# Row factors for four tiles at once, row scales on one engine, and six early tiles on GpSimd, in a fused mixer kernel

## The chip, the cores and the metric

The kernel runs on one core of a Trainium2 chip. The metric is the device time of one execution in microseconds. It computes one layer in float32 over 8 sequences of 2,048 rows of 512 numbers, that is 128 tiles of 128 rows.

The engines are named as in the profile: PE is TensorE, DVE is VectorE, ACT is ScalarE, POOL is GpSimd, SP is SyncE, which here issues nearly all DMAs.

## The reference, cut to what matters

```python
xn = (x - mean(x)) / sqrt(var(x) + 1e-5)              # per row
# recurrence over the rows of a sequence, per column
new_state = xt + state * d;  prev = the state before row t
v = (xn * mix_v + prev * (1 - mix_v)) @ Wv.T
r = sigmoid((xn * mix_r + prev * (1 - mix_r)) @ Wr.T)
s = r * (v @ Wo.T)
# int8 product: rows scaled by max|xn| / 127, columns of rhs by theirs
g = silu((round(xn / lhs_scale) @ round(rhs / rhs_scale)) * lhs_scale * rhs_scale)
out = x + s * g
```

`lhs_scale` is `max(max|xn|, 1e-12) / 127` for each row. The number 1e-12 is held in an extra column of `xn`.

## The kernel before, in words

The five engines each run a list of instructions of their own, in order, tied by semaphores. The work is a software pipeline over slots: slot `u` holds for every engine its part of several tiles. In slot `u` an engine finishes tile `u`, multiplies tile `u + 1`, makes integers for tile `u + 2`, scales rows of tile `u + 4`, takes the row maximum of tile `u + 6`, normalises tile `u + 10` and takes the row statistics of tile `u + 12`. `of(n, k)` names the slot in which tile `n` is `k` tiles ahead. The slots −1 to 2 are written out, then a loop on the chip runs 16 slots a turn (`each_slot`), and the last slots are written out again. `fill()` is what each engine does before slot −1, mostly the weights' preparation.

Four tiles make a group (`GT = 4`). The columns are cut into four chunks of 128. In slot `u` one chunk of one group is mixed: the recurrence is a scan along 512 rows of a chunk. TensorE needs all four chunks of a group before the group's first tile, so in every fourth slot.

What one slot does, per engine, in its order:

- DVE: `product_back` (the integer product times its scales), `row_sums` (bn_stats of tile `u + 12`), `scan`, `mix_r_in`, `mix_v_in`, `row_moments` (the aggregation of bn_stats), `row_maximum`, `lower_half_v` (v_lo), `gate_v`, and every second slot `row_inverses`.
- ACT: two scaled copies W of the turned rows, the sigmoid of the integer product, the integers, `normalise` (xn), the sigmoid of R, the upper halves r_hi and v_hi, its part of `halves`, every second slot `row_scales` (lscale), and y.
- POOL: two products into `gate`, r_lo, its part of `halves`, the addition into `x_sb`, and every second slot the row factors of two tiles: vpe (variance plus eps), rstd (to the power −0.5), mrs and nmr.
- PE: three float16 products for each of four chunks for R, the same for VO, and four for F, in all 28 a slot.
- SP: the rows' way through DRAM. `halves` is stored (`split_rows`), and read back transposed into xT. ACT's first W of a group waits for the group's four tiles.

The semaphores that the change touches: `bn_part` counts bn_stats, `stats_done` the aggregations, `rstd_done` the finished sets of factors, `xn_done` normalised tiles, and `lscale_done` ACT's row scales.

Of the kernel before, what the change touches and what calls it, by code (L numbers as in the profile page):

```python
# [29 lines left out]
ALU = mybir.AluOpType  # L30
# [12 lines left out]
def mixer_kernel(nc, x, time_decay, mix_k, mix_v, mix_r, Wk, Wv, Wr, Wo, rhs, out):  # L43
# [15 lines left out]
    with ExitStack() as ctx:  # L59
# [21 lines left out]
        lscale = sb("lscale", [P, GS, GT])  # L81
# [90 lines left out]
        bn_part, stats_done = sem("bn_part"), sem("stats_done")  # L172
        rstd_step, rstd_done = sem("rstd_step"), sem("rstd_done")
        xn_done, amax_done, lscale_done, linv_done = sem("xn_done"), sem("amax_done"), sem("lscale_done"), sem("linv_done")
# [17 lines left out]
        def each_slot(eng, slot):  # L192
# [8 lines left out]
            for u in range((B - 1) * SEQ + 3, NT):  # L201
                slot(u, u)
# [25 lines left out]
        def pairs(u, r, ahead):  # L228

            return (u + ahead) // 2 if isinstance(u, int) else (u - r) // 2 + (r + ahead) // 2  # L230

# [32 lines left out]
        def _(sp):  # L264
# [11 lines left out]
            def store_halves(t):  # L276
                g = t // GT
                sp.wait_ge(act_split, t - 2 * GT + 1)
# [62 lines left out]
        def _(pe):  # L341
# [14 lines left out]
            def turn_chunk(u, r):  # L356
                c = (r + 6) % GT
                g = ((r + 6) // GT) % 2
                wait(pe, xn_done, u + 6 - c + GT)
# [116 lines left out]
        def _(act):  # L476
# [87 lines left out]
            def split_upper(u, r):  # L564
                first = 1 if r % 2 == 1 else 2
                wait(act, xn_done, u + 11)
# [12 lines left out]
            def slot(u, r):  # L579
# [9 lines left out]
                if live(u, 10):  # L589
                    normalise(u, r)  # L590
# [5 lines left out]
                for v, q in split_tiles(u, r):  # L596
                    split_upper(v, q)
                if live(u, 6):
                    row_scales(u, r)
# [3 lines left out]
            def fill():  # L603
# [6 lines left out]
                row_scales(*of(1, 6))  # L610
# [11 lines left out]
                normalise(*of(4, 10))  # L622
# [7 lines left out]
                normalise(*of(5, 10))  # L630
# [6 lines left out]
                row_scales(*of(3, 6))  # L637
# [3 lines left out]
                normalise(*of(6, 10))  # L641
# [5 lines left out]
                normalise(*of(7, 10))  # L647
# [6 lines left out]
                act.copy(rscale[:, :], F_ps[:, :]).then_inc(rscale_ready, 1)  # L654
                upper_wvo(3)
                normalise(*of(8, 10))
# [6 lines left out]
        def _(dve):  # L663
# [96 lines left out]
            def row_sums(u, r):  # L760
                ring, p = (r + 12) % RING, (r + 12) % 2
# [282 lines left out]
```

## Time and profile before

| what | value |
|---|---|
| median of 3 runs | 834.27 us (833.5 to 835.04) |
| the profiled execution | 833.85 us |
| its span, first to last instruction | 831.8 us |
| mean granted TensorE clock | 0.998 of full speed |
| PE busy | 808.6 us, 97% of the span |
| DVE busy | 779.2 us, 94% |
| ACT busy | 779.0 us, 94% |
| POOL busy | 760.6 us, 91% |

The time of an execution is about 2 us more than the span. Busy times of neighbouring instructions overlap at their ends, so the distance from one start to the next says more than a duration. In the chain of work that ended last, POOL has 54% of the span, DMA 15% and PE 10%. An engine's idle time costs only where someone waits for it.

### The profile page before, as it was taken

To read this page: it belongs to the slowest core of one execution; us is meant where nothing else is said; L and a number is where in the kernel's file an instruction comes from. 1 tells how busy PE (TensorE), PEld (TensorE's weight loads), DVE (VectorE), ACT (ScalarE), POOL (GpSimd) and SP (SyncE) were. 2 spreads that over 40 slices of the span, in tenths; PEclk is the share of its full clock that TensorE was granted. 3 is DMA by queue.
4 is the path that set the end of the run, shared out by engine and by line. 5 is a ranking of instruction groups with operands and counts; after the bars stand their busy time and mean duration, and the time that the engine had idled before them with its cause. 6 is when DMAs were issued, how large, how long until landed. Compare 5 with 4: busy or idle time off the path is not lost.

```text
span 831.8 us, 14504 instructions
## 1 busy us (share of the span) xinstructions
PE 808.6 (97%) x3709; PEld 366.2 (44%) x3709; DVE 779.2 (94%) x1258; ACT 779.0 (94%) x1360; POOL 760.6 (91%) x900
## 2 busy tenths in 40 slices
PE   3999999999999999999999999999999999999998
PEld 3544444444444444444444444444444444444444
DVE  7989999999999999999999999999999999999973
ACT  6989999999999999999999999999999999999862
POOL 2669999999999999999999999999999999999885
PEclk9999999999999999999999999999999999999999
DMA  9247877877777777767777777777777777776421
GB/s 323 70 116 187 177 198 191 188 194 194 196 189 194 196 189 195 197 184 198 200 194 190 189 202 186 199 197 192 191 191 201 188 196 194 188 191 159 127 72 56
DMA packets 252802, 151.34 MB, mean 182 GB/s; under 512 B 202460, under 2 KB 202728, under 8 KB 252776
## 3 DMA queue, kind: packets, MB, share of 16 engines
q1 hardware_dynamic: 252752, 151.05, 68.5%
q8 instruction: 8, 0.13, 0.1%
q14 instruction: 18, 0.15, 0.1%
q10 hardware_dynamic: 24, 0.01, 0.0%
HBM read 37.75 MB, written 65.01 MB: 124 GB/s over the span
## 4 chain that ended last, share of the span: by engine, by line
POOL 54%; DMA 15%; issue 14%; PE 10%; ACT 5%; SPq 1%; DVE 1%; POOLq 1%; ACTq 0%; DVEq 0%
POOL gate L981 14%; POOL gate L985 12%; POOL r_lo L935 11%; DMA xT<-split_rows 8%; DMA split_rows<-halves 6%; POOL x_sb L996 6%; POOL halves L975 4%; POOL rstd L957 4%; ACT gate L573 1%; PE R_ps L427 1%; PE R_ps L429 1%; PE R_ps L428 1%; PE VO_ps L429 1%; PE F_ps L441 1%; PE VO_ps L428 1%
## 5 line engine op out<-in xcount | busy, mean ns | idle before, releaser
L427 PE MATMUL R_ps<-wr_hi,r_hi 128*128 128x512 f16 x512 | 194.0, 379 | 5.4 <-ACT gate L577 2.4
L429 PE MATMUL R_ps<-wr_hi,r_lo 128*128 128x512 f16 x512 | 194.0, 379 | 0.0
L428 PE MATMUL R_ps<-wr_lo,r_hi 128*128 128x512 f16 x512 | 194.0, 379 | 0.0
L427 PE MATMUL VO_ps<-wvo_hi,v_hi 128*128 128x512 f16 x512 | 193.6, 378 | 0.3 <-DVE gate L816 0.2
L428 PE MATMUL VO_ps<-wvo_lo,v_hi 128*128 128x512 f16 x512 | 193.6, 378 | 0.0
L429 PE MATMUL VO_ps<-wvo_hi,v_lo 128*128 128x512 f16 x512 | 193.6, 378 | 0.0
L985 POOL TENSOR_TENSOR gate<-gate 128x512 f32<-128x512 f32 x127 | 162.0, 1276 | 18.2
L981 POOL TENSOR_TENSOR gate<-gate 128x512 f32<-128x512 f32 x127 | 161.9, 1275 | 16.9 <-ACT gate L573 15.9
L996 POOL TENSOR_TENSOR x_sb<-x_sb,gate 128x512 f32<-128x512 f32 x127 | 162.0, 1275 | 0.3
L736 DVE TENSOR_TENSOR_SCAN state<-XT,state,xT 128x512 f32<-128x512 f32 x120 | 153.4, 1279 | 6.1 <-ACT W L521 5.6
L935 POOL TENSOR_TENSOR r_lo<-r,r_hi 128x512 f16<-128x512 f32 x128 | 148.7, 1161 | 9.8 <-ACT r_hi L526 9.8
L441 PE MATMUL F_ps<-wq,qT 128*128 128x512 bf16 x508 | 130.4, 379 | 0.0
L542 ACT ACTIVATE xn<-x_sb,nmr,rstd 128x512 f32<-128x512 f32 x128 | 104.2, 816 | 10.9 <-POOL nmr L966 5.8
L816 DVE SCALAR_TENSOR_TENSOR gate<-VO_ps,wback,gate 128x512 f32<-128x512 f32 x127 | 94.3, 743 | 13.7 <-PE VO_ps L429 13.7
L744 DVE SCALAR_TENSOR_TENSOR r<-state,bmix,W 128x512 f32<-128x512 f32 x128 | 95.7, 748 | 11.6 <-DVE state L736 1.3
L792 DVE SCALAR_TENSOR_TENSOR gate<-F_ps,lscale,rscale 128x512 f32<-128x512 f32 x127 | 93.6, 737 | 0.2
L758 DVE TENSOR_TENSOR v_lo<-Y_ps,v_hi 128x512 f16<-128x512 f32 x124 | 85.8, 692 | 7.8 <-ACT v_hi L532 2.4
L752 DVE SCALAR_TENSOR_TENSOR Y_ps<-state,bmix,W 128x512 f32<-128x512 f32 x124 | 92.9, 750 | 0.0
L549 ACT ACTIVATE y<-xn,linv 128x512 int16<-128x512 f32 x128 | 91.9, 718 | 0.0
L766 DVE BATCH_NORM_STATS2 bn<-x_sb 128x6 f32<-128x512 f32 x128 | 87.5, 683 | 3.9 <-DMA x_sb<-in_L_attn_x_dram 3.8
L573 ACT ACTIVATE gate<-gate 128x512 f32<-128x512 f32 x128 | 79.1, 618 | 12.8 <-DVE gate L792 12.7
L516 ACT ACTIVATE W<-xT,amix 128x512 f32<-128x512 f32 x120 | 82.0, 683 | 8.4 <-DMA xT<-split_rows 7.4
(130 smaller groups left out, 1241.3 us busy)
## 6 DMA issues: line engine op xcount, KB each, us to landing
x_sb<-in_L_attn_x_dram SPq DMA_DIRECT2D x128, 256.0 KB, 2.8
out_dram<-x_sb SPq DMA_DIRECT2D x127, 256.0 KB, 2.5
split_rows<-halves SPq DMA_DIRECT2D x120, 256.0 KB, 2.2
yT<-y SPq DMA_TRANSPOSE x128, 2.4
xT<-split_rows SPq DMA_TRANSPOSE x120, 3.3
gate<-in_L_attn_Wo_dram SPq DMA_DIRECT2D x1, 1024.0 KB, 8.1
state<-in_L_attn_Wv_dram SPq DMA_DIRECT2D x1, 1024.0 KB, 10.6
gate<-in_L_attn_Wr_dram SPq DMA_DIRECT2D x1, 1024.0 KB, 12.7
```

The costliest lines, as they stand in the source:

```text
L427: pe.matmul(bank[:, out], hi[:, g, c, cols], w_hi[:, c, out], start=(c == 0), stop=False)
L428: pe.matmul(bank[:, out], hi[:, g, c, cols], w_lo[:, c, out], start=False, stop=False)
L429: last = pe.matmul(bank[:, out], lo[:, g, c, cols], w_hi[:, c, out], start=False, stop=(c == HC - 1))
L441: last = pe.matmul(bank[:, :], qT[:, (r + 1) % GT, c * P:(c + 1) * P], wq[:, c, :], start=(c == 0), stop=(c == HC - 1))
L542: act.activation(xn[:, g * GT + j, 0:H], x_sb[:, ring, :], ACT.Identity, bias=nmr[:, g, j:j + 1], scale=rstd[:, g, j:j + 1]).then_inc(xn_d ...
L736: dve.tensor_tensor_scan(state[:, c, k + 1:k + GTOK + 1], rate[:, c:c + 1].to_broadcast([P, GTOK]), turned(u, r), state[:, c, k:k + 1], AL ...
L744: dve.scalar_tensor_tensor(out=r32[:, p, :], in0=state[:, c, k:k + GTOK], scalar=bmix[:, 1, c:c + 1], in1=tr_ps[:, :], op0=ALU.mult, op1=A ...
L816: dve.scalar_tensor_tensor(out=p2[:, (r + 1) % 2, :], in0=VO_ps[:, :], scalar=wback[:, 0:1], in1=sr[:, (r + 1) % 2, :], op0=ALU.mult, op1= ...
L935: pool.tensor_tensor(r_lo[:, g, c, :], r32[:, p, :], r_hi[:, g, c, :], ALU.subtract).then_inc(r_lo_done, 1)
L981: pool.tensor_tensor(sf[:, r % 2, :], sf[:, r % 2, :], f1[:, r % 2, :], ALU.mult).then_inc(silu_done, 1)
L985: pool.tensor_tensor(sf[:, r % 2, :], sf[:, r % 2, :], p2[:, r % 2, :], ALU.mult).then_inc(prod_done, 1)
L996: pool.tensor_tensor(x_sb[:, r % RING, :], x_sb[:, r % RING, :], sf[:, r % 2, :], ALU.add).then_inc(out_done, 1)
```

## The change

It does five things.

1. POOL normalises tiles 4 to 9 in place of ACT, and copies the halves of tiles 8 and 9 alone. A semaphore `xn_pooled` counts them.
2. POOL takes row factors for four tiles at once, in every fourth slot, once the fill is over. The statistics run 14 tiles ahead instead of 12; slots −1 to 1 take two tiles each.
3. In DVE's slot the wait for `bn_part` stands ahead of the scan instead of behind it, and `row_moments` comes right after the scan.
4. The row scales are DVE's: the reciprocal of the maximum, then a product with 127. ACT's `row_scales` is gone; the 1/127 of the product's way back is in `rscale`.
5. The loop on the chip has six turns instead of seven; 16 more slots are written out.

```diff
-            with eng.Fori(0, B - 1) as b:
+            with eng.Fori(0, B - 2) as b:
...
             def normalise(u, r):
                 j, g, ring = (r + 10) % GT, ((r + 10) // GT) % 2, (r + 10) % RING
-                wait(act, rstd_done, pairs(u, r, 10) + 1)
+                if isinstance(u, int) and u + 10 < 12:
+                    act.wait_ge(rstd_done, (u + 10) // 2 + 1)
+                else:
+                    wait(act, rstd_done, groups(u, r, 10) + 4)
...
-            def row_scales(u, r):
-                ja, ga, gs = (r + 6) % GT, ((r + 6) // GT) % 2, ((r + 6) // GT) % GS
-                if ja % 2 == 1:
-                    wait(act, amax_done, u + 7)
-                    act.activation(lscale[:, gs, ja - 1:ja + 1], amax[:, ga, ja - 1:ja + 1], ACT.Copy,
-                                   scale=1.0 / INT8_MAX).then_inc(lscale_done, 1)
...
             def row_inverses(u, r):
+                ja, ga, gs = (r + 6) % GT, ((r + 6) // GT) % 2, ((r + 6) // GT) % GS
+                if ja % 2 == 1:
+                    wait(dve, amax_done, u + 7)
+                    dve.reciprocal(arec[:, gs, ja - 1:ja + 1], amax[:, ga, ja - 1:ja + 1]).then_inc(arec_done, 1)
+
+            def row_steps(u, r):
                 ja, gs = (r + 6) % GT, ((r + 6) // GT) % GS
                 if ja % 2 == 1:
-                    wait(dve, lscale_done, pairs(u, r, 6) + 1)
-                    dve.reciprocal(linv[:, gs, ja - 1:ja + 1], lscale[:, gs, ja - 1:ja + 1]).then_inc(linv_done, 1)
+                    wait(dve, arec_done, pairs(u, r, 6) + 1)
+                    dve.scalar_tensor_tensor(out=linv[:, gs, ja - 1:ja + 1], in0=arec[:, gs, ja - 1:ja + 1], scalar=INT8_MAX,
+                                             in1=arec[:, gs, ja - 1:ja + 1], op0=ALU.mult, op1=ALU.max).then_inc(linv_done, 1)
...
-                if live(u, 12):
+                for t in two_tiles(u):
+                    row_sums(*of(t, 14))
+                if live(u, 14) and not two_tiles(u):
                     row_sums(u, r)
+                    wait(dve, bn_part, u + 15)
                 if live(u, 5):
                     scan(u, r)
-                if live(u, 12):
-                    wait(dve, bn_part, u + 13)
+                for t in two_tiles(u):
+                    row_moments(*of(t, 14))
+                if live(u, 14) and not two_tiles(u):
+                    row_moments(u, r)
                 if live(u, 5):
                     mix_r_in(u, r)
                     mix_v_in(u, r)
-                if live(u, 12):
-                    row_moments(u, r)
...
+            def factors_of(u, r):
+
+                t = (r + 14) % GT
+                if isinstance(u, int) and u + 14 < 12:
+                    return slice(t - 1, t + 1), (u + 14) // 2
+                return slice(0, GT), groups(u, r, 14) + 3
...
+            def normalise(t):
+                j, g = t % GT, (t // GT) % 2
+                pool.wait_ge(rstd_done, t // 2 + 1)
+                pool.tensor_scalar(xn[:, t % (2 * GT), 0:H], x_sb[:, t, :], rstd[:, g, j:j + 1], nmr[:, g, j:j + 1],
+                                   ALU.mult, ALU.add).then_inc(xn_pooled, 1)
+
+            def first_rows():
+
+                for t in range(2 * GT, 10):
+                    normalise(t)
+                    pool.wait_ge(xn_pooled, t + 1 - GT)
+                    pool.tensor_copy(row_halves(t - 10, 0, HC), row_bits(t - 10, 0, HC)).then_inc(pool_split, 1)
```

How DVE's list stands in one slot inside the loop, before. The first row is `row_sums`; the register instruction computes a value to wait for. The words in brackets are the semaphores for which an instruction waits.

```order
146 L766 BN_STATS bn<-x_sb 128x6 [waits x_loaded1]
147 L736 SCALAR_TENSOR_TENSOR state<-XT,state,xT 128x512 [waits tmix_done]
148 L260 REGISTER_ALU
149 L744 SCALAR_TENSOR_TENSOR r<-state,bmix,W 128x512 [waits r_lo_done,scan_done,bn_part]
150 L752 SCALAR_TENSOR_TENSOR Y_ps<-state,bmix,W 128x512 [waits v_lo_done]
151 L771 BN_AGGR mv<-bn 128x2
152 L260 REGISTER_ALU
153 L776 TENSOR_REDUCE amax<-xn 128x1 [waits xn_done]
154 L758 TENSOR_TENSOR v_lo<-Y_ps,v_hi 128x512 [waits v_hi_done]
```

The same engine and the same place in the changed kernel, one slot and the head of the next (its line numbers are its own).

```order
140 L759 BN_STATS bn<-x_sb 128x6 [waits x_loaded2]
141 L264 REGISTER_ALU
142 L729 SCALAR_TENSOR_TENSOR state<-XT,state,xT 128x512 [waits tmix_done,bn_part]
143 L764 BN_AGGR mv<-bn 128x2
144 L737 SCALAR_TENSOR_TENSOR r<-state,bmix,W 128x512 [waits r_lo_done,scan_done]
145 L745 SCALAR_TENSOR_TENSOR Y_ps<-state,bmix,W 128x512 [waits v_lo_done]
...
151 L759 BN_STATS bn<-x_sb 128x6 [waits x_loaded3]
152 L264 REGISTER_ALU
153 L264 REGISTER_ALU [waits bn_part]
154 L729 SCALAR_TENSOR_TENSOR state<-XT,state,xT 128x512 [waits tmix_done]
```

The wait for `bn_part` has gone from mix_r to the scan, and the aggregation from behind mix_v to behind the scan. In five of the loop's 16 slots the wait stands on a register instruction, as in the last rows.

POOL's list after its fill's last set of factors, before: r_lo of slot −1, the halves of tiles 8 and 9 in two copies, and slot 0's first product into `gate`.

```order
40 L935 TENSOR_TENSOR r_lo<-r,r_hi 128x512 [waits r_hi_done]
41 L950 TENSOR_TENSOR vpe<-mv,eps 128x2 [waits stats_done]
42 L975 COPY halves<-xn 128x2x256
43 L975 COPY halves<-xn 128x2x128
44 L957 TENSOR_TENSOR rstd<-vpe,neg_half 128x2 [waits rstd_step]
...
47 L981 TENSOR_TENSOR gate<-gate 128x512 [waits sf_done]
```

The same place in the changed kernel.

```order
42 L1034 TENSOR_SCALAR xn<-x_sb,rstd,nmr 128x512 [waits rstd_done]
43 L1042 COPY halves<-xn 128x1024 [waits xn_pooled]
44 L1034 TENSOR_SCALAR xn<-x_sb,rstd,nmr 128x512 [waits rstd_done]
45 L1042 COPY halves<-xn 128x1024 [waits xn_pooled]
46 L949 TENSOR_TENSOR r_lo<-r,r_hi 128x512 [waits r_hi_done]
47 L970 TENSOR_TENSOR vpe<-mv,eps 128x2 [waits stats_done]
48 L976 TENSOR_TENSOR rstd<-vpe,neg_half 128x2 [waits rstd_step]
...
51 L1013 TENSOR_TENSOR gate<-gate 128x512 [waits sf_done]
```

Two normalisations have come in, and the copies are whole (1,024 numbers a partition).

## Rows read from the trace of the kernel before

**Rows 1.** Timeline of PE, mid loop; start us, us, engine, line, operation.

```profile
407.81 0.38 PE L427 MATMUL R_ps<-wr_hi,r_hi 128*128 128x512 f16 x1
...
413.86 0.38 PE L427 MATMUL R_ps<-wr_hi,r_hi 128*128 128x512 f16 x1
```

**Rows 2.** Timeline of POOL, a slot with factors and one without.

```profile
405.37 1.27 POOL L981 TENSOR_TENSOR gate<-gate 128x512 f32<-128x512 f32 x1
...
409.63 0.70 POOL L957 TENSOR_TENSOR rstd<-vpe,neg_half 128x2 f32<-128x2 f32 x1
...
411.95 1.28 POOL L981 TENSOR_TENSOR gate<-gate 128x512 f32<-128x512 f32 x1
...
417.69 1.27 POOL L981 TENSOR_TENSOR gate<-gate 128x512 f32<-128x512 f32 x1
```

**Rows 3.** Timeline of DVE, one slot mid loop.

```profile
403.57 0.74 DVE L792 SCALAR_TENSOR_TENSOR gate<-F_ps,lscale,rscale 128x512 f32<-128x512 f32 x1
404.23 0.68 DVE L766 BATCH_NORM_STATS2 bn<-x_sb 128x6 f32<-128x512 f32 x1
404.83 1.26 DVE L736 TENSOR_TENSOR_SCAN state<-XT,state,xT 128x512 f32<-128x512 f32 x1
406.19 0.75 DVE L744 SCALAR_TENSOR_TENSOR r<-state,bmix,W 128x512 f32<-128x512 f32 x1
406.85 0.75 DVE L752 SCALAR_TENSOR_TENSOR Y_ps<-state,bmix,W 128x512 f32<-128x512 f32 x1
407.51 0.17 DVE L771 BATCH_NORM_AGGREGATE mv<-bn 128x2 f32<-128x6 f32 x1
...
408.25 0.69 DVE L758 TENSOR_TENSOR v_lo<-Y_ps,v_hi 128x512 f16<-128x512 f32 x1
408.86 0.74 DVE L816 SCALAR_TENSOR_TENSOR gate<-VO_ps,wback,gate 128x512 f32<-128x512 f32 x1
409.52 0.15 DVE L783 RECIPROCAL linv<-lscale 128x2 f32<-128x2 f32 x1
409.59 0.73 DVE L792 SCALAR_TENSOR_TENSOR gate<-F_ps,lscale,rscale 128x512 f32<-128x512 f32 x1
```

**Rows 4.** Timeline of ACT and DVE in the slot after that.

```profile
412.03 0.82 ACT L542 ACTIVATE xn<-x_sb,nmr,rstd 128x512 f32<-128x512 f32 x1
...
412.93 0.75 DVE L752 SCALAR_TENSOR_TENSOR Y_ps<-state,bmix,W 128x512 f32<-128x512 f32 x1
...
414.44 0.69 DVE L758 TENSOR_TENSOR v_lo<-Y_ps,v_hi 128x512 f16<-128x512 f32 x1
```

**Rows 5.** Timeline of DVE in slot 3 and slot 114; in brackets idle before.

```profile
73.10 1.28 DVE L736 TENSOR_TENSOR_SCAN state<-XT,state,xT 128x512 f32<-128x512 f32 x1 [1.01 <-ACT W L521]
74.58 0.75 DVE L744 SCALAR_TENSOR_TENSOR r<-state,bmix,W 128x512 f32<-128x512 f32 x1 [0.19 <-DVE state L736]
...
752.56 1.28 DVE L736 TENSOR_TENSOR_SCAN state<-XT,state,xT 128x512 f32<-128x512 f32 x1
```

**Rows 6.** Timeline of DVE in a late slot, past the last statistics.

```profile
776.61 1.28 DVE L736 TENSOR_TENSOR_SCAN state<-XT,state,xT 128x512 f32<-128x512 f32 x1 [0.57 <-ACT W L521]
777.93 0.75 DVE L744 SCALAR_TENSOR_TENSOR r<-state,bmix,W 128x512 f32<-128x512 f32 x1
778.59 0.75 DVE L752 SCALAR_TENSOR_TENSOR Y_ps<-state,bmix,W 128x512 f32<-128x512 f32 x1
...
779.99 0.69 DVE L758 TENSOR_TENSOR v_lo<-Y_ps,v_hi 128x512 f16<-128x512 f32 x1
```

**Rows 7.** Timeline of DVE in the fill; L686 waits for L685, L687 for nothing.

```profile
9.19 0.20 DVE L685 RECIPROCAL cpow<-cinv 128x8 f32<-128x8 f32 x1
9.43 0.17 DVE L686 TENSOR_TENSOR amix<-mixtd,cpow 128x8 f32<-128x8 f32 x1
9.51 0.16 DVE L687 TENSOR_TENSOR bmix<-omix,cpow 128x8 f32<-128x8 f32 x1
```

**Rows 8.** Timeline of ACT at the end of its fill, tile 8.

```profile
45.51 0.81 ACT L542 ACTIVATE xn<-x_sb,nmr,rstd 128x512 f32<-128x512 f32 x1 [3.23 <-POOL nmr L966]
```

More of the change, by code:

```diff
@@ L80, in mixer_kernel @@
         amax = sb("amax", [P, 2, GT])
-        lscale = sb("lscale", [P, GS, GT])
+        arec = sb("arec", [P, GS, GT])
         linv = sb("linv", [P, GS, GT])
@@ L197, in each_slot @@
                 slot(u, u)
-            with eng.Fori(0, B - 1) as b:
+            with eng.Fori(0, B - 2) as b:
                 for r in range(3, SEQ + 3):
                     slot(b * SEQ + r, r)
-            for u in range((B - 1) * SEQ + 3, NT):
+            for u in range((B - 2) * SEQ + 3, NT):
                 slot(u, u)
@@ L230, in pairs, with pooled @@
             return (u + ahead) // 2 if isinstance(u, int) else (u - r) // 2 + (r + ahead) // 2
+        def pooled(t):
+            return isinstance(t, int) and GT <= t < 10
         def by_dma(u, r, ahead):
@@ L277, in store_halves @@
                 g = t // GT
-                sp.wait_ge(act_split, t - 2 * GT + 1)
+                if not pooled(t):
+                    sp.wait_ge(act_split, t - 9)
                 sp.wait_ge(pool_split, t - 2 * GT + 1)
@@ L358, in turn_chunk @@
                 g = ((r + 6) // GT) % 2
-                wait(pe, xn_done, u + 6 - c + GT)
+                pe.wait_ge(xn_pooled if g == 1 else xn_done, GT)
                 wait(pe, scan_done, u + 5)
@@ L588, in slot @@
                     integers(u, r)
-                if live(u, 10):
+                own = live(u, 10) and not pooled(u + 10)
+                if own:
                     normalise(u, r)
@@ L595, in slot @@
                     upper_v(u, r)
[L596 to L599, printed above, removed]
+                if own:
+                    split_upper(u, r)
                 if live(u, 4):
@@ L889, in fill @@
                 row_inverses(*of(1, 6))
+                row_steps(*of(1, 6))
                 fold_maxima(1)
@@ L975, in split_lower, with add_rows @@
                 pool.tensor_copy(row_halves(r, 0, first), row_bits(r, 0, first)).then_inc(pool_split, 1)
+            def add_rows(u, r):
+                wait(pool, prod_done, u + 1)
+                pool.tensor_tensor(x_sb[:, r % RING, :], x_sb[:, r % RING, :], sf[:, r % 2, :], ALU.add).then_inc(out_done, 1)
             def slot(u, r):
+                if isinstance(u, int) and u == -1:
+                    first_rows()
+                    lower_r(u, r)
+                    row_factors(*of(11, 14))
+                    return
+                factors = live(u, 14) and r % GT == 1
                 if live(u, 0) and not ending(u):
@@ L981, in slot @@
                     pool.tensor_tensor(sf[:, r % 2, :], sf[:, r % 2, :], f1[:, r % 2, :], ALU.mult).then_inc(silu_done, 1)
-                if live(u, 0) and not ending(u):
                     wait(pool, p2_done, u + 1)
@@ L987, in slot @@
                     lower_r(u, r)
[L988 removed]
+                if factors:
                     row_variances(u, r)
[L990 to L992 removed]
+                if live(u, 10):
+                    split_lower(u, r)
+                if factors:
                     row_roots(u, r)
                 if live(u, 0) and not ending(u):
[L995 to L997 removed]
+                    add_rows(u, r)
+                if factors:
                     row_shifts(u, r)
[L1000 to L1004 removed]
+                    row_biases(u, r)
+            def normalise(t):
[8 more added lines that the diff above has]
+                    pool.tensor_copy(row_halves(t - 10, 0, HC), row_bits(t - 10, 0, HC)).then_inc(pool_split, 1)
+            def fill():
+                row_factors(*of(1, 14))
+                row_factors(*of(3, 14))
+                row_factors(*of(5, 14))
+                normalise(4)
+                normalise(5)
+                row_factors(*of(7, 14))
+                normalise(6)
+                normalise(7)
                 lower_r(*of(0, 5))
```

129 lines of the change are left out of this document (60 added, 69 removed).

## The prediction

> **What bounds the kernel now.** I read the timeline of the middle of the loop first, engine by engine, and then the places where an order or a wait differs: the last slots, the first slots, the fill. A slot is the work on one tile of 128 rows; four slots make a group, since TensorE can begin a group's first tile only with all four chunks of the mixed rows.
>
> TensorE issues 28 products of 512 columns in a slot, at the full granted clock. From one slot's first product to the next is 413.86 − 407.81 = 6.05 us [rows 1]. That is the floor: 24.20 us in four slots.
>
> GpSimd (POOL) needs 411.95 − 405.37 = 6.58 us for a slot with row factors and 417.69 − 411.95 = 5.74 us for one without [rows 2], together 12.32 us, over TensorE's 12.10. So POOL is late, and what it hands on is late. The reader should see where that arrives: on VectorE (DVE). DVE's scan stands at 73.10 in slot 3 and at 752.56 in slot 114 [rows 5], which makes 679.46 / 111 = 6.12 us a slot, 0.07 over TensorE's floor. Its own least slot is the sum of its start-to-start distances there: product_back 0.66, bn_stats 0.60, scan 1.36, mix_r 0.66, mix_v to v_lo 1.40, v_lo 0.61, gate 0.66, and a reciprocal of 0.07 every second slot: 5.95 + 0.035 = 5.985 us. The other 0.135 us are waits for others, as here: mix_v to v_lo is 414.44 − 412.93 = 1.51 instead of 1.40 [rows 4], since ScalarE (ACT) began its xn only at 412.03, when POOL's factors came.
>
> So DVE, TensorE and POOL lie within 2% of one another. The question is not what POOL saves, but what DVE needs after the change.
>
> **The change, part by part.**
>
> *POOL's factors, four columns at once.* A four-slot round loses one of its two sets. A set costs the difference of the two slots, about 0.8 to 1.0 us [rows 2]. Against that, the power runs over four columns instead of two. Its step of 0.70 us for two columns [rows 2] is the only row; growth x lies between nothing and 0.67. I take 0.35, the middle, because no other width stands in the trace. POOL's round of 24.64 us falls to about 24.64 − 0.9 + 0.35 = 24.1 at most, and lower where it no longer waits. POOL stops being the bound.
>
> *xn and its factors.* Today every even slot's v_lo is late by 0.11 us [rows 3, 4]. After the change only one slot in four waits for fresh factors, and these come x later. Against this stand DVE's longer slot (below, some 0.15 us) and POOL beginning its slot on time. I put the remaining lateness at x − 0.27, so 0.08 us in four slots; bounds 0 and 0.40.
>
> *bn_stats, then its own wait, then the scan.* This is the term that decides. Before, bn_part was waited for behind the scan, where it was long met; bn_stats to scan is 404.83 − 404.23 = 0.60 us, less than bn_stats' own 0.68 [rows 3]. Now the scan waits for bn_stats to be complete. What does a wait for the engine's own last result cost? A scan of 1.28 us is followed by mix_r after 777.93 − 776.61 = 1.32 [rows 6]: duration plus 0.04. A reciprocal of 0.20 is followed by an operation that waits for it after 9.43 − 9.19 = 0.24, while one of 0.17 is followed by one that does not wait after 9.51 − 9.43 = 0.08 [rows 7]. So bn_stats will take 0.68 + 0.04 = 0.72 instead of 0.60: +0.12 us in each slot.
>
> The Trainium skill, page VectorE: DVE Perf Modes, section "The DRAIN you can't avoid", says otherwise for a chain of copies: eight with a semaphore after each took as long as eight with one at the end, "the semaphore costs nothing extra here". The small operations disagree [rows 7]. By the rule the 0.12 would be 0; that is the first rival.
>
> *One wait fewer at mix_r.* It loses its third semaphore. With three it follows the scan by 1.36 [rows 3], with two by 1.32 [rows 6]: −0.04. In the loop's listing five of 16 slots have the wait for bn_part on a register instruction of its own ahead of the scan. The like of it today is the slot after the branch, where scan to mix_r is 74.58 − 73.10 = 1.48 [rows 5], 0.12 more than 1.36. So +0.12 × 5/16 = +0.04 a slot in the loop.
>
> *The aggregation moves between scan and mix_r.* There it lies under the scan's drain and costs nothing. But it saves nothing either: mix_v to v_lo is 1.40 with the aggregation in between [rows 3] and 779.99 − 778.59 = 1.40 in the last slots, which have none [rows 6]. v_lo waits for ACT's v_hi, and v_hi for mix_v.
>
> *Row scales on DVE.* One more small operation every second slot, 0.08 us [rows 7]; bounds 0.07 (the reciprocal [rows 3]) and 0.15. ACT loses its lscale. ACT had room and gives the room to nobody.
>
> *DVE's sum.* 0.66 + 0.72 + 1.32 + 0.66 + 1.40 + 0.61 + 0.66 = 6.03; the two small operations 0.15 / 2 = 0.075; the split waits 0.04; late factors 0.08 / 4 = 0.02. Together 6.16 us, against 6.12 now and TensorE's 6.05. DVE becomes the bound by itself, where before it was held up to 6.12 by POOL. Over 111 slots: +4.4 us. The 15 slots that now stand written out behind the shorter loop have no split waits: −0.6.
>
> *The start.* ACT waits 3.23 us before xn of tile 8 at 45.51 [rows 8], since POOL is late with its factors. Tiles 8 and 9 go to POOL, and ACT goes on at once. POOL pays: two normalisations and two whole copies before slot 0. The nearest row for the first is 1.27 us, a product of 512 columns [rows 2]; the copies have no row of their size, and I put them at 1 us each as an estimate. That is 4.5 us on POOL where 3.23 are won on ACT. POOL had waited for ACT there, so not all is lost, and the next gate is the scan of slot 3, which waited 1.01 us for ACT [rows 5]. Bounds are 0 and 3.2; I take half, −1.6. The normalisations of tiles 4 to 7 leave ACT in the fill, but TensorE is busy with the weights' products there until its first slot; I give nothing for them, and it costs nothing, since POOL waited.
>
> *Sum.* The profiled execution took 833.85 us with a span of 831.8; the median of the runs is 834.27, so 0.4 above. 833.85 + 4.4 − 0.6 − 1.6 = 836.05. I forecast 836.1 us: slightly slower.
>
> **The rivals.**
>
> 1. *The own wait costs nothing* (faster). Then DVE's slot is 6.16 − 0.12 − 0.04 = 6.00, under TensorE's 6.05, and TensorE sets the pace. 111 × (6.05 − 6.12) − 1.6 = −9.4: 824.5 us, up to 828 with odd waits for the transposes left. The small operations [rows 7] and the scan's 1.32 [rows 6] speak against it. It decides once the wait costs under 0.08 instead of 0.12: then DVE's slot is below today's 6.12. This is also what the page's rule would give. Chance 0.20.
> 2. *Both small terms fall well.* The power doesn't grow with its columns (−0.02 a slot), and the start gives its whole 3.2: 836.05 − 2.2 − 1.6 = 832.2 us. With one of the two it is 834. Speaks for it: ACT's wait of 3.23 is whole on record. Against: POOL's added 4.5 us. Chance 0.25, half of it within 0.2% of today.
> 3. *The power costs by the column* (slower still). With x = 0.67 the late factors cost 0.40 in four slots instead of 0.08, +0.08 a slot, +8.9 us: 845 us. Chance 0.13.
>
> My own forecast, DVE as the bound with 834.5 to 841, gets 0.42.
>
> **How the numbers follow.** No change means within 0.2% of 834.27, which is 832.6 to 835.9 and about what three such runs can tell. Slower: 0.13 for the third rival, 0.32 of my own case's 0.42, 0.05 of the second rival's 0.25, in all 0.50. Same: 0.10 of my own case and 0.07 of the second rival, 0.17. Faster: 0.20 for the first rival and the second's other 0.13, 0.33. The range has to hold 8 in 10: from 827, so that it takes in the upper part of the first rival, to 844, just short of the third's full price. The likeliest case's own range is 834.5 to 841.
>
> **What the changed profile would show.** If I am right: bn_stats to scan is 0.72 us in nearly every slot; DVE's idle ahead of v_lo stays; scan to scan is 6.14 to 6.18 in the loop and about 6.12 in the written-out slots; POOL waits for ACT's sigmoid in most slots, over 30 us in all; TensorE stalls some 0.4 us at each group's first tile; the scan of slot 3 stands near 71.5. If bn_stats to scan is still 0.60 to 0.65, the first rival holds. The power's mean over four columns decides the third: 0.70 is x = 0, 1.4 is its full price. I would be wrong, too, if DVE found its wait hidden under one for ACT's W that it has anyhow, or if the longer written-out part cost the engines their instructions in time.

## The result, and the profile after

The changed kernel is slower: 877.34 us median (872.3 to 878.27, 4 runs) against 833.88 (832.53 to 835.04, 4 runs), a ratio of 1.0509 with an interval of 1.0465 to 1.0553. The forecast was 836.1 us with 844 as its upper bound, so the direction was right and the size missed by 41 us.

The page of the changed kernel: engines with busy us, share of the span and instructions, and the chain of work that ended last.

```profile
span 876.4 us, 14179 instructions
...
PE 819.6 (94%) x3645; PEld 356.7 (41%) x3709; DVE 813.8 (93%) x1322; ACT 774.6 (88%) x1288; POOL 746.2 (85%) x790
...
POOL 21%; DMA 20%; DVE 19%; issue 15%; ACT 12%; PE 9%; SPq 3%; ACTq 0%; DVEq 0%; POOLq 0%
```

The span grew by 44.6 us. ACT and POOL are less busy than before, as intended; DVE is busy for 34.6 us more (813.8 against 779.2), with 1,322 instructions where the kernel before has 1,258. Something of DVE's has become longer. And DMA has 20% of the chain, against 15% before.

DVE's scan of slot 3 stands at 71.98 and that of slot 114 at 797.04 (the second and the 113th of 121 scan rows from slot 2 on). That is 725.06 / 111 = 6.53 us a slot, against 6.12 [rows 5]. So 725.06 − 679.46 = 45.6 us were lost, slot by slot and all along the kernel, and the start gave back 1.1.

First the operation that grew. Timeline of DVE in two slots of the changed kernel (start us, us, engine, line, operation), the end of one and the end of the slot two later:

```profile
390.03 0.15 DVE L781 RECIPROCAL arec<-amax 128x2 f32<-128x2 f32 x1
390.10 0.73 DVE L821 SCALAR_TENSOR_TENSOR gate<-VO_ps,wback,gate 128x512 f32<-128x512 f32 x1
390.75 0.84 DVE L787 SCALAR_TENSOR_TENSOR linv<-arec 128x2 f32<-128x2 f32 x1
391.51 0.74 DVE L797 SCALAR_TENSOR_TENSOR gate<-F_ps,amax,rscale 128x512 f32<-128x512 f32 x1
...
402.99 0.15 DVE L781 RECIPROCAL arec<-amax 128x2 f32<-128x2 f32 x1
403.07 0.73 DVE L821 SCALAR_TENSOR_TENSOR gate<-VO_ps,wback,gate 128x512 f32<-128x512 f32 x1
403.71 0.15 DVE L787 SCALAR_TENSOR_TENSOR linv<-arec 128x2 f32<-128x2 f32 x1
403.78 0.74 DVE L797 SCALAR_TENSOR_TENSOR gate<-F_ps,amax,rscale 128x512 f32<-128x512 f32 x1
```

POOL at the same moments:

```profile
390.29 1.28 POOL L1002 TENSOR_TENSOR x_sb<-x_sb,gate 128x512 f32<-128x512 f32 x1
...
403.46 1.03 POOL L976 TENSOR_TENSOR rstd<-vpe,neg_half 128x4 f32<-128x4 f32 x1
```

The new product of two columns (`linv<-arec`) takes 0.15 us at 403.71 and 0.84 at 390.75. At 390.75 POOL is in its addition into `x_sb`, which ends at 390.29 + 1.28 = 391.57; the product ends at 391.59. At 403.71 POOL is in its power operation. Over the kernel the product takes 148 ns at the least, 610 in the median and 1,170 at the most:

```profile
L787 DVE SCALAR_TENSOR_TENSOR linv<-arec x64: 148/610/1170, 25.0 to 842.9; 128x2 f32<-128x2 f32 x64
```

Then the wait that came. From the list of waits of the changed kernel (us in total, times, longest):

```profile
POOL gate L1013 <- ACT gate L574: 68.4, 70, 2.0
...
ACT r_hi L531 <- DVE r L737: 41.3, 78, 2.3
...
DVE bn L759 <- DMA x_sb<-in_L_attn_x_dram: 22.3, 35, 2.6
...
ACT xn L550 <- POOL nmr L988: 9.2, 30, 0.9
```

POOL and ACT now wait for DVE's results, 68.4 and 41.3 us, and DVE waits for rows of x, 22.3 us in 35 times. The same wait in the list of the kernel before:

```profile
DVE bn L766 <- DMA x_sb<-in_L_attn_x_dram: 3.8, 3, 2.5
```

SP's queue and DVE in the changed kernel show what the load goes through:

```profile
412.60 0.56 SPq L336 DMA_DIRECT2D out_dram<-x_sb  x1
413.24 1.28 SPq L298 DMA_TRANSPOSE xT<-split_rows  x1
415.49 0.34 SPq L324 DMA_DIRECT2D x_sb<-in_L_attn_x_dram  x1
```

```profile
417.05 0.74 DVE L797 SCALAR_TENSOR_TENSOR gate<-F_ps,amax,rscale 128x512 f32<-128x512 f32 x1
418.45 0.69 DVE L759 BATCH_NORM_STATS2 bn<-x_sb 128x6 f32<-128x512 f32 x1 [0.66 <-DMA x_sb<-in_L_attn_x_dram]
```

`x_sb` holds 16 tiles. The rows for statistics 14 ahead go where the finished tile's output still lies. The output's store is issued at 412.60. Then SP's list has a transposed read, whose issue keeps SP until 413.24 + 1.28 = 414.52, and only then the load, which is issued at 415.49, when the store has landed. The statistics begin at 418.45, when the load has landed too. The chain that ended last goes through such a pair again and again; two of its pieces:

```profile
412.60 2.88 DMA out_dram<-x_sb
415.49 2.93 DMA x_sb<-in_L_attn_x_dram
```

With statistics 12 ahead the same load had two slots more.

### The profile page after: what moved, and what is told of

Same layout as the page of the kernel before. It is cut to its first block, busy times and chain, and to the rows that moved or that the text cites. A ratio compares the mean times of both kernels' runs of the same rounds, so it can differ in the third digit from the quotient of the medians.

```text
span 876.4 us, 14179 instructions
## 1 busy us (share of the span) xinstructions
PE 819.6 (94%) x3645; PEld 356.7 (41%) x3709; DVE 813.8 (93%) x1322; ACT 774.6 (88%) x1288; POOL 746.2 (85%) x790
## 4 chain that ended last, share of the span: by engine, by line
POOL 21%; DMA 20%; DVE 19%; issue 15%; ACT 12%; PE 9%; SPq 3%; ACTq 0%; DVEq 0%; POOLq 0%
DMA x_sb<-in_L_attn_x_dram 10%; DMA out_dram<-x_sb 7%; POOL gate L1013 5%; POOL gate L1016 5%; DVE bn L759 4%; DVE r L737 4%; DVE Y_ps L745 4%; POOL rstd L976 3%; POOL r_lo L949 3%; POOL x_sb L1002 3%; ACT halves L569 2%; ACT y L557 2%; ACT W L521 2%; ACT gate L574 2%; ACT W L526 2%
## 5 line engine op out<-in xcount | busy, mean ns | idle before, releaser
L1013 POOL TENSOR_TENSOR gate<-gate 128x512 f32<-128x512 f32 x127 | 161.7, 1274 | 68.8 <-ACT gate L574 68.4
L446 PE MATMUL F_ps<-wq,qT 128*128 128x512 bf16 x444 | 116.5, 379 | 3.4
L531 ACT CAST r_hi<-r 128x512 f16<-128x512 f32 x128 | 78.8, 616 | 42.9 <-DVE r L737 41.3
L759 DVE BATCH_NORM_STATS2 bn<-x_sb 128x6 f32<-128x512 f32 x128 | 87.7, 687 | 24.0 <-DMA x_sb<-in_L_attn_x_dram 22.3
L550 ACT ACTIVATE xn<-x_sb,nmr,rstd 128x512 f32<-128x512 f32 x122 | 99.2, 814 | 9.2 <-POOL nmr L988 9.2
L432 PEld LDWEIGHTS R_ps<-wr_hi,r_hi 128*128 128x128 f16 x512 | 49.8, 97 | 110.6 <-issue 38.8
L797 DVE SCALAR_TENSOR_TENSOR gate<-F_ps,amax,rscale 128x512 f32<-128x512 f32 x127 | 94.3, 742 | 0.2
```

What stands on the lines that cost most here:

```text
L432: pe.matmul(bank[:, out], hi[:, g, c, cols], w_hi[:, c, out], start=(c == 0), stop=False)
L446: last = pe.matmul(bank[:, :], qT[:, (r + 1) % GT, c * P:(c + 1) * P], wq[:, c, :], start=(c == 0), stop=(c == HC - 1))
L759: dve.bn_stats(bn[:, p, :], x_sb[:, ring, :]).then_inc(bn_part, 1)
L1013: pool.tensor_tensor(sf[:, r % 2, :], sf[:, r % 2, :], f1[:, r % 2, :], ALU.mult).then_inc(silu_done, 1)
```

## The experiments

Each ratio is against runs of the kernel before that were taken beside it on the same chip; their median lay between 833.1 and 836.0 us. So a difference of two times that were taken on different chips can be off by a microsecond or two.

### Each of the two causes taken out

The first run takes one SBUF input from the product: the reciprocals lie in unused columns of a PSUM bank.

```diff
-                    dve.reciprocal(arec[:, gs, ja - 1:ja + 1], amax[:, ga, ja - 1:ja + 1]).then_inc(arec_done, 1)
+                    dve.reciprocal(recs(u, r), amax[:, ga, ja - 1:ja + 1]).then_inc(arec_done, 1)
...
-                    dve.scalar_tensor_tensor(out=linv[:, gs, ja - 1:ja + 1], in0=arec[:, gs, ja - 1:ja + 1], scalar=INT8_MAX,
-                                             in1=arec[:, gs, ja - 1:ja + 1], op0=ALU.mult, op1=ALU.max).then_inc(linv_done, 1)
+                    dve.scalar_tensor_tensor(out=linv[:, gs, ja - 1:ja + 1], in0=recs(u, r), scalar=INT8_MAX,
+                                             in1=minus_one[:, 0:2], op0=ALU.mult, op1=ALU.max).then_inc(linv_done, 1)
```

> The changed kernel, but DVE's small product for linv reads its reciprocal from PSUM and a constant from SBUF, one SBUF input instead of two. Theory A (the linv product with two SBUF inputs waits until GpSimd's running operation over SBUF has ended): every linv product takes 0.15 us, its start-to-start distance falls from a mean of 0.42 to about 0.08, and the time falls by about 55 x 0.68 = 37 us at most (every second one is slow, 0.75 instead of 0.07, 28 of them), so 28 x 0.68 = 19 us: near 858. Rival B (a wait for the engine's own reciprocal, or the operation itself, is slow): the product stays at 0.8 us every second time, and the time stays near 877. Rival C (DVE's time there was cover for the late rows of x): the products are short, but the wait for x grows by as much, and the time falls by under 8 us.

Measured: 870.26 us (868.89 to 871.06), ratio 1.0434 [1.0394, 1.0473]. From slot 3 on, where the reciprocals lie in PSUM, each of the 60 products takes 0.15 us:

```profile
L794 DVE SCALAR_TENSOR_TENSOR linv<-XT,minus_one x60: 148/149/152, 76.0 to 834.8; 128x2 f32<-128x2 f32 x60
```

In 31 of them it begins inside POOL's addition. But only 7 us of 43 came back, as rival C had it, since the wait for x grew from 22.3 to 34.0 us: a DVE that is early at the statistics only waits there for longer.

The second takes out the wait for x. The statistics read a tile that was loaded earlier (so those of other rows are computed, 12 tiles ahead).

```diff
-                ring, p = (r + 14) % RING, (r + 14) % 2
-                turns = (u + 14) // RING if isinstance(u, int) else (u - r) // RING + (r + 14) // RING
+                k = 14 if isinstance(u, int) and u < 3 else 12
+                ring, p = (r + k) % RING, (r + 14) % 2
+                turns = (u + k) // RING if isinstance(u, int) else (u - r) // RING + (r + k) // RING
```

> The changed kernel, but from slot 3 on bn_stats reads the tile 12 ahead, which has long been loaded, instead of the tile 14 ahead; all else is the same. The statistics are those of other rows. Theory A (the load for the tile 14 ahead is issued one slot before its use, and lands too late): DVE's wait for x, 22.3 us in the changed kernel, goes, product_back to bn_stats falls from a mean of 0.81 to about 0.66, 0.15 x 111 = 17 us: near 860. Rival C (the wait was cover for something else that comes as late): the wait goes and another of the same size stands in its place, time within 4 us of 877.

Measured: 858.71 us (858.34 to 859.59), ratio 1.0296 [1.0259, 1.0334]. The third has both edits, with the same statistics of other rows.

> Both edits together: linv's product with one SBUF input, and statistics of the rows 12 ahead (other rows' statistics). If the sum of my prediction was right but for these two terms that it did not have, this is its kernel: near 836, with DVE as the bound at 6.13 to 6.18 us a slot. Rival: if something else is wrong in it too (late factors, row copies on GpSimd, the written-out slots), it stays over 845. If DVE's own wait ahead of the scan costs nothing, it falls to 828 or less.

Measured: 835.54 us (834.57 to 836.81, 10 runs), ratio 1.0024 [1.0009, 1.004]. With both out, 42 of the 43 us are gone, and 835.54 stands beside a sum of 836.05. Singly the edits give 7.1 and 18.6 us, together 41.8: either loss hides in the other. Counted from below, with the three kernels on one chip, the product alone costs 858.71 − 835.54 = 23.2 us, and statistics that must wait for the load cost 870.26 − 835.54 = 34.7.

### The product in the order of before

The kernel before, with the row scales by DVE (two SBUF inputs) and nothing else of the change.

```diff
-                    wait(dve, lscale_done, pairs(u, r, 6) + 1)
-                    dve.reciprocal(linv[:, gs, ja - 1:ja + 1], lscale[:, gs, ja - 1:ja + 1]).then_inc(linv_done, 1)
+                    wait(dve, amax_done, u + 7)
+                    dve.reciprocal(arec[:, gs, ja - 1:ja + 1], amax[:, ga, ja - 1:ja + 1]).then_inc(arec_done, 1)
...
+            def row_steps(u, r):
```

> The kernel before with one part of the change alone: the row scales by DVE, with the product that has two SBUF inputs. Theory A: the product is slow whenever GpSimd runs an operation over SBUF at that time, about every second time or more, 0.7 us each: DVE's least slot of 5.985 us grows by 0.17 to 0.35, over the 6.12 of today; 845 to 860. Rival B (the product is slow only beside the changed order of things): within 3 us of 834.

Measured: 832.98 us (830.68 to 835.69, 10 runs), ratio 0.9996 [0.9976, 1.0015]. The product took 150 ns in the median. The theory's number failed here. What the trace shows is where the product falls; DVE's row, then POOL's:

```profile
408.59 0.15 DVE L778 SCALAR_TENSOR_TENSOR linv<-arec 128x2 f32<-128x2 f32 x1
```

```profile
408.63 0.70 POOL L957 TENSOR_TENSOR rstd<-vpe,neg_half 128x2 f32<-128x2 f32 x1
409.29 1.27 POOL L996 TENSOR_TENSOR x_sb<-x_sb,gate 128x512 f32<-128x512 f32 x1
```

With factors for pairs, POOL takes its power in each slot that has the product, and 57 of the 60 products from slot 3 on begin 0.60 to 0.75 us ahead of the addition. With factors for four tiles, every second such slot has no power, and the addition moves up into its place: 31 products begin inside it, and all but the one that began with it took 0.82 to 1.17 us. That was still only two things seen together, so it was tried by itself: DVE's list as above, and on POOL the power goes behind the addition.

```diff
-                if live(u, 12) and (r + 12) % 2 == 1:
-                    row_roots(u, r)
                 if live(u, 0) and not ending(u):
                     wait(pool, prod_done, u + 1)
...
                 if live(u, 12) and (r + 12) % 2 == 1:
+                    row_roots(u, r)
                     row_shifts(u, r)
```

> The kernel before with row scales by DVE with two SBUF inputs (832.98 us, product 0.15 us long, POOL in its power operation beside it, 408.6 us against 408.63), and POOL takes the power behind the addition into x_sb instead of ahead of it. DVE's list is unchanged. Theory: the product waits for as long as POOL's addition runs; in most of the 62 odd slots it takes 0.5 to 1.2 us in place of 0.15, and the time is 840 to 865 us. Rival: what slows it is something in the changed kernel's own order (four tiles' factors, statistics 14 ahead); then it stays at 0.15 us and the time within 2 us of 833.

Measured: 878.01 us (871.32 to 881.69, 4 runs), ratio 1.0521 [1.0478, 1.0565], so more than the theory's 840 to 865. The rows of this kernel, DVE's, POOL's and the product's group (ns at least, median, most):

```profile
400.19 1.20 DVE L778 SCALAR_TENSOR_TENSOR linv<-arec 128x2 f32<-128x2 f32 x1
...
400.11 1.27 POOL L994 TENSOR_TENSOR x_sb<-x_sb,gate 128x512 f32<-128x512 f32 x1
...
L778 DVE SCALAR_TENSOR_TENSOR linv<-arec x64: 148/1186/1283, 25.0 to 836.3; 128x2 f32<-128x2 f32 x64
```

The product begins 0.08 us into the addition and ends with it, at 401.39 and 401.38. Of the 60 products from slot 3 on, 46 begin inside the addition and take 0.94 to 1.28 us; the 14 that begin 0.03 to 0.12 us ahead of it take 0.15 to 0.17. The control has the same swap and the reciprocals in PSUM, as in the first experiment's diff.

> The kernel above with the reciprocals in PSUM, so that the product has one SBUF input. Theory: the product takes 0.15 us in each slot, whatever POOL runs, and the time is 832 to 835 us: the swap itself costs next to nothing, since POOL's three steps up to the factors end where they ended. Rival: the swap delays the factors by itself; then ACT's wait for them grows and this kernel is as slow as the one above.

Measured: 839.85 us (838.28 to 842.08, 7 runs), ratio 1.0048 [1.0025, 1.0072]. The product is 149 ns long from slot 3 on. Most products begin a little ahead of the addition here (411.62 and 411.64, for one), where two SBUF inputs cost nothing either; but ten begin 0.01 to 0.35 us inside it, and they too take 0.15. Of the 5.25% between the last kernel and the run without the swap (1.0521 against 0.9996, 44 us) the second SBUF input alone makes 878.01 − 839.85 = 38 us. The swap itself costs the rest, more than the theory's nothing and far less than the rival's whole, though by the rival's way: ACT waits 21.9 us for the factors, in 58 times, against 13.8 in the kernel with the scales on DVE and no swap, and 5.8 in the kernel before.

### What the own wait costs

The run with both edits, and the wait for `bn_part` and the aggregation stand as in the kernel before (the statistics are again those of other rows).

```diff
                     row_sums(u, r)
-                    wait(dve, bn_part, u + 15)
                 if live(u, 5):
                     scan(u, r)
...
+                    wait(dve, bn_part, u + 15)
                 if live(u, 5):
                     mix_r_in(u, r)
                     mix_v_in(u, r)
+                if live(u, 14) and not two_tiles(u):
+                    row_moments(u, r)
```

> The kernel with both edits (one SBUF input for linv, statistics of the rows 12 ahead; 835.5 us), and with the wait for bn_stats behind the scan and the aggregation behind mix_v, as in the kernel before. Theory (DVE's wait for its own bn_stats costs 0.12 to 0.2 us a slot): bn_stats to scan falls from a mean of 0.74 to about 0.60 to 0.65, scan to mix_r grows from 1.32 to 1.36, DVE's least slot is about 6.02 and TensorE's 6.05 sets the pace; 827 to 830. Rival (the wait costs nothing, or hides under the wait for ACT's W): within 1.5 us of 835.5.

Measured: 830.09 us (828.68 to 831.85, 6 runs), ratio 0.9963 [0.9946, 0.9981]. bn_stats to scan is back at 0.60. The wait costs 835.54 − 830.09 = 5.5 us, together with the place of the aggregation, which was moved with it; mix_v to v_lo is 1.40 at the least in both.

### The statistics later in the slot

Two kernels with the statistics behind mix_v and the aggregation behind v_lo: the changed one (with one SBUF input) and the one before.

```diff
-                    row_sums(u, r)
-                    wait(dve, bn_part, u + 15)
...
                     mix_v_in(u, r)
+                if live(u, 14) and not two_tiles(u):
+                    row_sums(u, r)
```

> The changed kernel, computing all that the reference asks, with linv's product from one SBUF input, and bn_stats of the tile 14 ahead moved from ahead of the scan to behind mix_v, where DVE waits for ACT's v_hi anyhow; the aggregation behind v_lo. The row of x then has 2.7 us more to land, and DVE's least slot is 0.65 + 1.32 + 0.66 + 0.66 + 0.60 + 0.61 + 0.61 + 0.09 + 0.66 + 0.07 = 5.93 us, under TensorE's 6.05. Theory: no wait for x is left, TensorE sets the pace, 824 to 828. Rival (the loop through x_sb, its store and its next load is the bound by itself): the wait for x stays over 5 us, and the time over 832.

> The kernel before, with only that move of bn_stats behind mix_v (12 tiles ahead as it was), to tell what of the gain is the order and what the change's. DVE's least slot falls from 5.985 to about 5.9, but GpSimd's two slots of 6.58 and 5.55 us hold 6.07. Expected 829 to 833. If it equals the kernel above, the four-tile factors are worth nothing.

Measured: 835.79 us (833.0 to 836.76), ratio 1.0013 [1.0, 1.0025], and 844.71 us (842.18 to 845.5), ratio 1.0124 [1.0098, 1.0151]. Both missed. Still, the first computes everything, and beside the 870.26 of the kernel with the statistics ahead of the scan it gives back 34 us, about the load's price, without statistics of other rows. It no longer waits for x beyond 3.7 us, but in both the factors come later; the wait of the first, then of the second kernel:

```profile
ACT xn L550 <- POOL nmr L996: 21.6, 30, 1.1
```

```profile
ACT xn L542 <- POOL nmr L966: 29.5, 60, 3.2
```

### The first part alone

The kernel before with tiles 4 to 9 on POOL.

```diff
-                if live(u, 10):
+                own = live(u, 10) and not pooled(u + 10)
+                if own:
                     normalise(u, r)
```

> The kernel before, with the change's first part alone: GpSimd normalises tiles 4 to 9 and copies the halves of tiles 8 and 9. I priced it at -1.6 us, bounds 0 and -3.2. Theory: ACT's wait of 3.23 us ahead of tile 8's xn is gone, the scan of slot 3 comes 1 to 2 us sooner than at 73.10, and the time is 832 to 833. Rival: GpSimd's added 4.5 us come back at slot 3, no change.

Measured: 832.14 us (830.76 to 833.15, 10 runs), ratio 0.9979 [0.9969, 0.9989], 1.85 us less than the 833.99 of the kernel before beside it.

### The load set free

In these three the last addition writes into `sf`, so that the load waits for the addition, not for the store. All compute everything, with one SBUF input for the product.

```diff
-                    wait(sp, out_stored[ring], turns * 16)
+                    wait(sp, out_done, u)
...
-                wait(act, out_done, u - 1)
+                wait(act, out_stored[(r - 2) % RING], turns * 16 + 16)
...
-                pool.tensor_tensor(x_sb[:, r % RING, :], x_sb[:, r % RING, :], sf[:, r % 2, :], ALU.add).then_inc(out_done, 1)
+                pool.tensor_tensor(sf[:, r % 2, :], x_sb[:, r % RING, :], sf[:, r % 2, :], ALU.add).then_inc(out_done, 1)
```

> The changed kernel, computing everything, with both missed terms taken out: the step size has one SBUF input, and the last addition writes its sum into sf instead of into x_sb, so that the load of tile u + 15 waits for the addition of tile u - 1 and no longer for its rows to be stored (in the run with one SBUF input alone the chain goes through a store of 2.7 us and then a load of 2.7 us in every fourth slot). The load stands ahead of the turn of the halves in SP's list. Theory: the wait for x is that round trip and nothing else; the statistics of 14 ahead then wait for x hardly at all and the time is that of the run with both taken out by other means, 834 to 838 us. Rival: the load is late because SP's list or the DMA queue is full; then DVE's wait for x stays above 15 us and the time near 860 to 870.

> The kernel before this one in the list, and the wait for the statistics' own last result stands behind the scan again, with the aggregation behind mix_v. Theory: 5.5 us less, as between the two runs on other rows' statistics: 829 to 832 us, faster than both kernels. Rival: the fixes cost something in the full kernel, for one the sigmoid of tile u + 2 now waits until tile u is stored; then 834 to 840, with a wait of ACT for the store in the list of waits.

Measured: 842.02 us (841.25 to 842.23), ratio 1.0104 [1.009, 1.0119], and 841.25 us (837.71 to 843.16), ratio 1.0092 [1.0073, 1.0111]. DVE's wait for x is down to 3.6 and 4.7 us, most of it in the fill, yet both are slower than forecast, 6.5 and 11 us above the two runs on other rows' statistics, 835.54 and 830.09. The second's rival had the sigmoid wait for the store; no such wait is in its list. The load stands ahead of the transposed read here, and ACT waits for that instead; in the second kernel:

```profile
ACT W L520 <- DMA xT<-split_rows: 14.1, 29, 2.6
```

The third has the load behind that read again.

```diff
+                for v, _ in split_tiles(u - 1, r - 1) if u > -1 else []:
+                    turn_halves(v + 10)
                 if live(u, 15):
...
-                for v, _ in split_tiles(u - 1, r - 1) if u > -1 else []:
-                    turn_halves(v + 10)
```

> As the run with the sums out of gate and the wait behind the scan, and SP's load of a row tile stands behind the turn of the halves again, as in the changed kernel; it still waits only for the addition. Theory: what the last two runs lost against 835.5 and 830.1 us is ACT's wait for the turned halves (14 us in 29 waits, 0 to 1 us where the load waited for the store), since the load now goes ahead of the turn on the one DMA queue; behind the turn that wait is back under 3 us, the wait for x stays under 6, and the time is 829 to 832 us. Rival: the load, no longer held back by the store, disturbs the turns wherever it stands in the list; then ACT's wait for the turned halves stays near 10 us or more and the time at 838 to 842.

Measured: 858.88 us (858.27 to 860.21), ratio 1.0299 [1.0274, 1.0325]. Half of the theory fell. ACT's wait for the read is gone (0.6 us), but DVE's for x is back:

```profile
DVE bn L759 <- DMA x_sb<-in_L_attn_x_dram: 29.6, 37, 2.5
```

SP's queue in this kernel:

```profile
401.71 0.56 SPq L335 DMA_DIRECT2D out_dram<-gate  x1
402.36 1.28 SPq L298 DMA_TRANSPOSE xT<-split_rows  x1
403.69 0.56 SPq L323 DMA_DIRECT2D x_sb<-in_L_attn_x_dram  x1
```

The issue of the read keeps SP for 1.28 us, and the load goes right behind it. DVE got its rows for 406.96 after 1.07 us of waiting. So the round trip through the store is not the whole of the load term. Setting the load free of the store gave back at most 870.26 − 858.88 = 11.4 us, some of it by the other edit, the wait behind the scan; with the load ahead of the read as well, 858.88 − 841.25 = 17.6 us more came back. SP's list has one place in a slot for both the read and the load, right behind the store, and whichever goes second is late. The two can hide in each other, and a load ahead of the read that still waits for the store was not tried.

### A kernel that is faster than both

The kernel before with the first part and the row scales on DVE with one SBUF input. Factors stay for pairs and statistics 12 ahead.

```diff
-                dve.scalar_tensor_tensor(out=f1[:, r % 2, :], in0=F_bank[:, :], scalar=lscale[:, (r // GT) % GS, r % GT:r % GT + 1],
+                dve.scalar_tensor_tensor(out=f1[:, r % 2, :], in0=F_bank[:, :], scalar=amax[:, (r // GT) % 2, r % GT:r % GT + 1],
```

> The kernel before with the first and the third part of the change alone (tiles 4 to 9 on GpSimd, row scales by DVE with one SBUF input); factors stay for pairs, 12 ahead. The first part gave 1.85 us and the scales 1.0 us when alone. Theory: they add up, 830.5 to 832 us, so that four tiles at once are worth 1 to 2 us or nothing against the kernel before this one in the list. Rival: factors for four tiles are worth the 0.27 us a slot in four that the prediction let stand, 8 us in all less the late ones; then this kernel is 3 us or more above the one with everything.

Measured: 829.76 us (829.06 to 830.74, 5 runs), ratio 0.9958 [0.9945, 0.9971]: faster than before by 0.4%, and as fast as the kernel on other rows' statistics with factors for four tiles (830.09). So no worth of factors for four tiles shows here. Its scan of slot 3 stands at 70.22 and that of slot 114 at 749.25, 6.12 us a slot as before; most of the gain, 2.9 us of 3.4, is there by slot 3.

## Why the prediction was wrong, point by point

- **Row scales on DVE: the first step that failed.** The sum had "one more small operation every second slot, 0.08 us", bounds 0.07 and 0.15. From the product's start to the next operation's it took 0.42 in the mean, 0.07 in quick slots and 0.75 to 0.93 in slow ones. It costs 23.2 us on its own. The bounds came from a reciprocal, which has one input; the product reads SBUF twice. The fill of before held such an instruction, and nobody asked why one of its kind was longer. DVE's rows there, then POOL's:

```profile
23.93 0.68 DVE L721 TENSOR_TENSOR rinv<-gate 128x512 f32<-128x512 f32 x1
...
25.27 1.11 DVE L721 TENSOR_TENSOR rscale<-gate 128x512 f32<-128x512 f32 x1
...
24.67 1.16 POOL L935 TENSOR_TENSOR r_lo<-r,r_hi 128x512 f16<-128x512 f32 x1 [1.59 <-ACT r_hi L526]
25.79 1.61 POOL L940 TENSOR_TENSOR v_lo<-v,v_hi 128x512 f16<-128x512 f32 x1
...
31.90 1.16 POOL L940 TENSOR_TENSOR v_lo<-v,v_hi 128x512 f16<-128x512 f32 x1
```

  `rscale<-gate`, two inputs from SBUF, takes 1.11 us beside POOL's r_lo where its like takes 0.68 with POOL idle. The Trainium skill, page SBUF — State Buffer, section "Who interferes with whom", has it that a DVE instruction with two SBUF inputs contends with a GpSimd instruction that reads SBUF, and that the ports they share are an exclusive lock. The run with the addition beside the product agrees (1.20 us, ending with the addition). Beside POOL's power operation, which reads SBUF too, the product took 0.15 (403.71, inside the power from 403.46), so there the trace does not agree.
- **The load of x: a term that the sum lacked, put at nothing without a reason.** It treated "the statistics run 14 tiles ahead" as free. SP loads tile `u + 15` in slot `u`, so two tiles more of lead leave the load one slot where it had three. In that slot it stands behind the finished tile's store and behind the transposed read in SP's list. That costs 34.7 us on its own. Without the store's wait alone at most 11.4 us came back, and 17.6 more with the load ahead of the read.
- **bn_stats, then its own wait: right.** Forecast 0.72 instead of 0.60; measured 0.71 to 0.73, and 0.80 to 0.83 in the slots whose wait has its own instruction (+0.09, forecast +0.12). The first rival, that it costs nothing, fell: the run without the wait is 5.5 us faster. But its own place was also overrated, since without it the kernel stood at 830.1 and not at the rival's 824.5: a slot is then (747.40 − 70.84) / 111 = 6.095 us, not TensorE's 6.05.
- **DVE as the bound at 6.16 us a slot: the size is right once both terms are out.** In that run the scans stand at 71.27 and 753.35, 682.08 / 111 = 6.145. That DVE alone sets the pace is not shown: it has 27% of the chain there, ACT 19% and POOL 18%, and the run without the wait, whose bn_stats to mix_r is 0.1 us shorter, is only 0.05 a slot faster.
- **The power over four columns: right.** 1.02 us on four columns against 0.70 on two, x = 0.32 where 0.35 was taken; the third rival (0.67) fell. The 0.35 was the middle of its bounds, so that it came so near is partly luck.
- **The aggregation saves nothing: right.** mix_v to v_lo is 414.94 − 413.54 = 1.40 as before.
- **The start: right in size.** −1.6 forecast, −1.85 measured by itself. The 1.6 was half of its bound, so that is partly luck. One of its parts was off: a normalisation on POOL took 0.87 us in the mean, not 1.27; a whole copy took 1.04 against an estimate of 1. The scan of slot 3 stands at 71.98, forecast 71.5.
- **Factors for four tiles at once.** POOL's busy time fell by 14.4 us, and it bought nothing that the runs can tell: the kernel with factors for pairs, the early tiles on POOL and the scales on DVE takes 829.76 us, against 830.09. The 0.07 us a slot that the prediction put down to POOL stood mostly in the first of the slots: the scan of slot 31 stands at 246.35 in the kernel before, so its pace was 173.25 / 28 = 6.19 up to there and 506.21 / 83 = 6.10 behind it. What such factors need, statistics 14 ahead, and what they bring, an addition that moves up beside the product, carried both losses.
- **What stays open.** Why the power operation leaves the second input alone, and whether a load with a place of its own, on another queue, would bring the full kernel to 830; neither was tried.

## What to carry to other kernels

Before an instruction is moved from one engine to another, read how many inputs it takes from SBUF and what POOL runs at that moment: a product of two columns cost 1.2 us beside an addition of 512. When a lead over a ring of buffers grows, follow the last buffer back through what frees it and through the list of the queue that loads it, for the lead comes out of the slack of that load. And when two losses can hide in each other, take out both as well as each: singly they gave back 7 and 19 us here, together 42.

## What the runs showed of the hardware that was not expected

- A DVE product of 128x2 with two SBUF inputs took 0.15 us beside POOL's power over 128x2 or 128x4, and up to 1.28 us beside POOL's addition of 128x512, until the addition ended. Begun 0.03 us or more ahead of the addition, it took 0.15 to 0.19. With one input in PSUM it took 0.15 beside either. A change of POOL's order alone, with DVE's list untouched, made a kernel 5% slower.
- It goes both ways: in the fill of before, in the rows shown above, POOL's v_lo took 1.61 us where DVE's `rscale<-gate` ran, against 1.16 for the next v_lo, at 31.90.
- A wait of DVE for its own last result added 0.12 us behind bn_stats, where its duration is 0.68 and the distance without a wait 0.60.
- On the one DMA queue, a load of 256 KB landed 2.7 to 2.9 us after its issue in the median, and 3.1 in the kernel where it followed right behind a transposed read, whose issue kept SP for 1.28 us; moving one load ahead of that read or behind it changed the kernel by 2%.
